# Two loops over expert tiles on one core: PE's first loop and the whole second loop written out tile by tile, expert words loaded in another place, and the normalised tile in four buffers

## Chip, cores and metric

The kernel runs on one core of a Trainium2 chip. The metric is the device time of one execution in microseconds. Before the change three runs took 1453.41, 1460.14 and 1460.08 us, median 1460.08.

## What is computed

The reference is a small network on 4096 tokens of 256 features, in four stages, each followed by a layer norm over the sum with its input: a state-space mixer, a mixture of 16 experts with the best four of each token, an attention with a strided pattern, and a mixture of 16 experts with the best two. The change touches the two mixtures. Cut to what they compute:

```python
# first mixture, for every token and each of its 4 experts e
h = silu(xt @ gate_e.T) * (xt @ up_e.T)          # 128 wide each
y += weight[token, e] * (h @ w2[e].T)
# second mixture, for every token and each of its 2 experts e
h = x @ W1[e] + b1[e]                            # 256 wide
h = (h - mean(h)) * rsqrt(var(h) + 1e-5) * g1[e] + be1[e]
h = gelu(h)
y += weight[token, e] * (h @ W2[e] + b2[e])
```

All arithmetic is in float32, the bias `b2` is added as three bfloat16 rows times ones.

## The kernel before

A stage ahead of each mixture sorts the tokens by expert into tiles of 128 slots, so that one tile belongs to one expert: 144 tiles in the first mixture (`SLOTS0`), 80 in the second (`SLOTS1`). The expert of each tile stands in `tile_exp`, one row of 32-bit words with six experts of four bits in each, and two words for every eight tiles.

`experts0` is the first loop over tiles, `experts1` the second. Both are software pipelines. POOL gathers the 128 rows of a tile from memory into one of eight `xg` buffers. PE transposes them (`pX`), an engine copies them to `xT`, PE multiplies by the expert's first weights (`pH`), the hidden tile is worked on, transposed (`pHT`), copied to `hT`, multiplied by the second weights (`pY`), scaled by the token's weight (`wcol`) into `yo`, and stored. The weights of all 16 experts lie on the core, and the expert is only a register that is added to an address.

In `experts0` a step of PE holds the transposes of tile s (L762), the first product of tile s-1 (L773), the transpose of tile s-2 (L780) and the second product of tile s-3 (L787). DVE copies `xT` (L829) and `wcol` (L834) and forms `hh` (L839). ACT forms `sg` (L803), `hT` (L808) and `yo` (L813), and SP stores `yo` from two buffers (L743).

In `experts1` a step of PE holds the transposes of tile s (L2282), the first product of s-1 (L2292), the transposes of the normalised tile s-7 (L2302), and bias and second product of s-9 (L2309, L2311). ACT copies `xT` (L2328), applies gelu with the expert's scale and bias to tile s-8 (L2339) and forms `yo` of tile s-10 (L2347). DVE does in one step, in this order: the normalised tile `hn` of s-6 (L2389) into one of two buffers, `wcol` of s-4 (L2398), `hb = pH + b1` of s-1 (L2404), its statistics (L2406, L2408), and after every fourth tile the inverse root of four variances in small dependent operations, half of them in one step (`root_begun`, L2367 to L2363) and half in the next (`root_ended`). POOL scatters `yo` (L2263) 14 tiles behind its gathers (L2258), in one program.

What sets the order: each engine has its own program, and the function `steps` (L433) writes it. It writes out the first steps, puts eight steps into a hardware loop (`Fori`, its counter and branch are at L441), and writes out the last ones. Inside the loop the tile number is a register, so the thresholds of waits are computed in registers. The class `Experts` (L660) loads the two words of an eight-tile group with `value_load` (L674), which the profile shows as TENSOR_LOAD with register operations and a SEQ_ASSERT behind it: one word ahead of step 0's first product, the other behind step 1's. In `experts1` PE and DVE hold two such readers (`new`, `old`), for tiles of this group and of the one before:

```python
    if on(1):
        ...
        e = new.of(q, 1)
    ...
    new.after(h, q)
    old.after(h, q)
```

In the profile an engine's name with a q (PEldq, DVEq) is its sequencer, which runs the loads, branches and register operations and hands the others on.

## Time and profile before

| what | value |
|---|---|
| median of three runs | 1460.08 us |
| the profiled execution's own time | 1463.15 us |
| its span, first to last instruction | 1461.3 us |
| mean granted TensorE clock | 0.883 |
| PE busy | 1153.2 us (79%) |
| DVE busy | 928.3 us (64%) |
| ACT busy | 564.4 us (39%) |
| POOL busy | 565.1 us (39%) |
| first loop, first transpose to last `yo` | 389.5 to 649.3 us |
| second loop, first transpose to last `yo` | 1137.7 to 1397.1 us |

The profile is of one execution, and the shares are means over the whole span. The two loops are each about 260 us of it, one after the other with other stages between, so each is to be read by its own stretch. A group's idle time is what its engine stood still just ahead of it, with the one that ended it; "issue" means that the profile shows nothing that was waited for.

### The profile page before, as it was taken

To read this page: it belongs to the slowest core of one execution; us is meant where nothing else is said; L and a number is where in the kernel's file an instruction comes from. 1 tells how busy PE (TensorE), PEld (TensorE's weight loads), DVE (VectorE), ACT (ScalarE), POOL (GpSimd) and SP (SyncE) were. 2 spreads that over 40 slices of the span, in tenths; PEclk is the share of its full clock that TensorE was granted. 3 is DMA by queue.
4 is the path that set the end of the run, shared out by engine and by line. 5 is a ranking of instruction groups with operands and counts; after the bars stand their busy time and mean duration, and the time that the engine had idled before them with its cause. 6 is when DMAs were issued, how large, how long until landed. Compare 5 with 4: busy or idle time off the path is not lost. (4 is left out here: it accounts for less than half of the span.)

```text
span 1461.3 us, 24114 instructions
## 1 busy us (share of the span) xinstructions
PE 1153.2 (79%) x4693; PEld 742.0 (51%) x4694; DVE 928.3 (64%) x2778; ACT 564.4 (39%) x1389; POOL 565.1 (39%) x581
## 2 busy tenths in 40 slices
PE   7999938967899999967788979864973788888820
PEld 3434317954577778754343434422651566666510
DVE  4667646747644444425798869394769566667637
ACT  3554445423545555532222210002653254545413
POOL 0000021101355555527777252073540466666422
PEclk9999968968699999988898999977985799999955
DMA  5000030146155555555444231400661232323253
GB/s 190 1 0 0 0 118 29 46 137 214 50 158 160 152 155 156 154 127 204 128 139 127 65 69 7 131 0 19 183 203 22 58 94 83 94 85 93 66 214 152
DMA packets 111093, 149.19 MB, mean 102 GB/s; under 512 B 37327, under 2 KB 90927, under 8 KB 110143
## 3 DMA queue, kind: packets, MB, share of 16 engines
q1 hardware_dynamic: 90306, 90.13, 19.0%
q0 software_dynamic: 20736, 58.49, 14.8%
q8 instruction: 19, 0.31, 0.1%
q14 instruction: 32, 0.26, 0.1%
HBM read 100.49 MB, written 48.08 MB: 102 GB/s over the span
## 5 line engine op out<-in xcount | busy, mean ns | idle before, releaser
L736 POOL DMA_INDIRECT e_xg<-x_d,slot_tok x144 | 136.2, 946 | 136.7 <-DVE e_wcol L834 100.0
L773 PE MATMUL e_pH<-R,e_xT 128*128 x576 | 151.9, 387 | 8.0 <-issue 7.6
L1341 POOL DMA_INDIRECT R<-y_d,slot_of x128 | 124.2, 970 | 63.6 <-issue 38.1
L2258 POOL DMA_INDIRECT e_xg<-x_d,slot_tok x80 | 77.3, 966 | 103.5 <-DVE e_wcol L2398 55.6
L773 PEld LDWEIGHTS e_pH<-R,e_xT 128*128 128x128 f32 x576 | 99.3, 193 | 20.4 <-issue 12.6
L2292 PE MATMUL e_pH<-R,e_xT 128*128 x320 | 88.4, 401 | 13.5 <-DVE e_hb L2404 7.7
L839 DVE TENSOR_TENSOR e_hh<-e_sg,e_pH 128x128 f32<-128x128 f32 x144 | 41.5, 288 | 88.3 <-ACT e_sg L803 88.2
L829 DVE COPY e_xT<-e_pX 128x256 f32<-128x256 f32 x144 | 61.1, 425 | 52.8 <-PE e_pX L762 51.3
L2263 POOL DMA_INDIRECT y_d<-e_yo,slot_dst x80 | 79.1, 989 | 39.0 <-issue 21.0
L2311 PE MATMUL e_pY<-R,e_hT 128*128 x320 | 94.1, 418 | 0.0
L787 PE MATMUL e_pY<-R,e_hT 128*128 x288 | 87.7, 387 | 0.4 <-issue 0.2
L427 POOL TENSOR_TENSOR mx_y_rs<-mx_y_var,half 128x32 f32<-128x32 f32 x1 | 5.4, 5433 | 205.8 <-DVE mx_y_var L418 205.8
L813 ACT ACTIVATE e_yo<-e_pY,e_wcol 128x256 f32<-128x256 f32 x144 | 68.3, 474 | 37.5 <-PE e_pY L787 17.7
L803 ACT ACTIVATE e_sg<-e_pH 128x128 f32<-128x128 f32 x144 | 39.9, 277 | 96.6 <-PE e_pH L773 96.5
L2339 ACT ACTIVATE e_hT<-e_pHT,be,g 128x128 f32<-128x128 f32 x160 | 64.6, 454 | 26.8 <-issue 19.1
L2328 ACT ACTIVATE e_xT<-e_pX 128x256 f32<-128x256 f32 x80 | 30.7, 384 | 113.0 <-PE e_pX L2282 113.0
L238 PE MATMUL mx_pA<-x,mx_w_in 128*128 x128 | 61.6, 637 | 14.2 <-ACT mx_work L306 8.0
L1507 PE MATMUL c_pQ<-w_qkv,c_lhs 128*128 128x512 f32 x128 | 71.4, 685 | 0.5 <-ACT c_lhs L1553 0.5
L2292 PEld LDWEIGHTS e_pH<-R,e_xT 128*128 128x128 f32 x320 | 57.4, 200 | 21.9 <-issue 16.9
L1845 POOL TENSOR_TENSOR R<-w_qkv,x 128x256 f32<-128x256 f32 (+1 forms) x20 | 36.0, 1837 | 73.6 <-DVEq L2023 73.6
L2311 PEld LDWEIGHTS e_pY<-R,e_hT 128*128 128x128 f32 x320 | 56.3, 196 | 14.8 <-issue 1.1
L1795 PE MATMUL at_bank<-R,ident_sb 128*128 128x256 f32 x128 | 55.8, 609 | 8.9 <-DVE R L1856 6.4
(373 smaller groups left out, 2677.6 us busy)
## 6 DMA issues: line engine op xcount, KB each, us to landing
y_d<-e_yo SPq DMA_DIRECT2D x144, 128.0 KB
R<-in_W SPq DMA_DIRECT2D x32, 256.0 KB
R<-y_d SPq DMA_DIRECT2D x16, 512.0 KB, 8.8
x<-in_x SPq DMA_DIRECT2D x1, 4096.0 KB, 14.0
x_d<-mx_work SPq DMA_DIRECT2D x8, 512.0 KB, 3.0
x<-x_d SPq DMA_DIRECT2D x8, 512.0 KB, 8.2
R<-in_w13T SPq DMA_DIRECT2D x1, 4096.0 KB, 17.0
R<-in_rope SPq DMA_DIRECT2D x4, 1024.0 KB, 11.1
```

Source lines behind the costliest of these rows:

```text
L238: mm = pe.matmul(ring[n % 2][:, :], w_in[:, k, m * P:(m + 1) * P], xin[:, k, bass.ds(b * L + g * 512, 512)], start=k == 0, stop=k == KD - 1)
L736: pool.indirect_dma_start(xg[t % 8][:, :], None, T["x1_d"], bass.IndirectOffsetOnAxis(ap=T["slot_tok"][:, t:t + 1], axis=0)).then_inc(x_in ...
L773: mm = pe.matmul(pH[r][:, 0:D], xT[r][:, k, :], w, start=k == 0, stop=k == KD - 1)
L787: pe.matmul(pY[r][:, 0:D], hT[r][:, :], w, start=True, stop=True).then_inc(y_full, 1)
L813: act.activation(yo[r][:, :], pY[r][:, 0:D], ACT.Identity, scale=wcol[(q - 3) % 8][:, :]).then_inc(y_done, 1)
L1341: pool.indirect_dma_start(yg[t % RING][:, k * D:(k + 1) * D], None, T["y_d"], bass.IndirectOffsetOnAxis(ap=T["slot_of"][:, t, k:k + 1], ax ...
L1507: mm = pe.matmul(pQ[u % 2][:, :], lhs[u % 2][:, k, :], w[:, k, 0:2 * D], start=False, stop=k == KD - 1)
L2258: pool.indirect_dma_start(xg[s % 8][:, :], None, T["x3_d"], bass.IndirectOffsetOnAxis(ap=T["slot_tok"][:, s:s + 1], axis=0)).then_inc(x_in ...
L2263: pool.indirect_dma_start(T["y_d"], bass.IndirectOffsetOnAxis(ap=T["slot_dst"][:, t:t + 1], axis=0), yo[t % YO][:, :], None).then_inc(y_st ...
L2292: mm = pe.matmul(pH[r][:, 0:D], xT[r][:, k, :], row(w1[:, :, k, :], e), start=k == 0, stop=k == KD - 1)
L2311: mm = pe.matmul(pY[r][:, 0:D], hT[r][:, k, :], row(w2[:, :, k, :], e), start=False, stop=k == KD - 1)
L2339: ins = act.activation(hT[r][:, k, :], pHT[r][:, k * P:(k + 1) * P], ACT.Gelu, scale=g1[:, k, bass.ds(e, 1)], bias=be1[:, k, bass.ds(e, 1)])
```

## The change

`written_out` writes every step of a program out, with the tile number a constant. PE's program of `experts0` and the programs of PE, ACT and DVE of `experts1` use it; DVE, ACT and SP of `experts0` keep their hardware loops and their `Experts`. A new class `Ahead` keeps each word in a register of its own and loads it once: the word of tile s+1 at the end of step s on PE, of tile s at the end of step s on DVE, that of the next tile behind gelu on ACT. In `experts1` `hn` has four buffers for two and `wcol` sixteen for eight; PE transposes the normalised tile one step later (s-8), its second product is one step later (s-10), ACT's gelu and `yo` are one step later (s-9, s-11), and POOL scatters 15 tiles behind. DVE's `hn` waits for the transposes of the tile four back, where it waited for that of two back.

```diff
--- before.py
+++ after.py
+def written_out(n, depth, unroll, body):
+    for s in range(n + depth):
+        body(s, s // unroll, s % unroll, lambda k: 0 <= s - k < n)
...
+class Ahead:
+
+
+    def __init__(self, eng, T, n):
+        self.eng, self.words, self.n, self.loaded = eng, T["tile_exp"], n, {}
+
+    def place(self, t):
+        j = t % 8 + Experts.BACK
+        return 2 * (t // 8) + j // Experts.IN, j % Experts.IN
+
+    def fetch(self, t):
+        if t < self.n and self.place(t)[0] not in self.loaded:
+            i = self.place(t)[0]
+            self.loaded[i] = self.eng.value_load(self.words[0:1, i:i + 1], min_val=0, max_val=E_ ** Experts.IN - 1)
+
+    def of(self, t):
+        i, j = self.place(t)
+        return (self.loaded[i] >> (4 * j)) & (E_ - 1)
...
@@ -751,7 +776,8 @@
                 pe.sem_inc(ht_full, 2)
                 pe.sem_inc(y_full, 2)
                 pe.wait_ge(T["w0_in"], T["w0_n"])
-                experts = Experts(pe, T, n)
+                experts = Ahead(pe, T, n)
+                experts.fetch(0)
 
                 def body(s, h, q, on):
                     if on(0):
@@ -762,17 +788,15 @@
                             mm = pe.transpose(pX[q % 2][:, k * P:(k + 1) * P], xg[q][:, k * P:(k + 1) * P],
                                               ident[:, :])
                         mm.then_inc(xT_full, 1)
-                    experts.before(h, q)
                     if on(1):
                         t, r = s - 1, (q - 1) % 2
-                        e = experts.of(q, 1)
+                        e = experts.of(t)
                         pe.wait_ge(xT_done, t + 3)
                         pe.wait_ge(hh_done, t + 1)
                         for k in range(KD):
                             w = w13[:, bass.ds(e, 1), k, :].rearrange("p a n -> p (a n)")
                             mm = pe.matmul(pH[r][:, 0:D], xT[r][:, k, :], w, start=k == 0, stop=k == KD - 1)
                         mm.then_inc(h_full, 1)
-                    experts.after(h, q)
                     if on(2):
                         t, r = s - 2, q % 2
                         pe.wait_ge(hh_done, t + 3)
@@ -780,12 +804,13 @@
                         pe.transpose(pHT[r][:, 0:P], hh[r][:, :], ident[:, :]).then_inc(ht_full, 1)
                     if on(3):
                         t, r = s - 3, (q - 3) % 2
-                        e = experts.of(q, 3)
+                        e = experts.of(t)
                         pe.wait_ge(ht_done, t + 3)
                         pe.wait_ge(y_done, t + 7)
                         w = w2[:, bass.ds(e, 1), :].rearrange("p a n -> p (a n)")
                         pe.matmul(pY[r][:, 0:D], hT[r][:, :], w, start=True, stop=True).then_inc(y_full, 1)
-                steps(pe, n, 3, 8, body)
+                    experts.fetch(s + 1)
+                written_out(n, 3, 8, body)
...
@@ -2222,16 +2242,16 @@
 
 
 def experts1(nc, T, n, pre):
-    HB, YO, LAG = 8, 4, 14
+    HB, YO, LAG = 8, 4, 15
     with ExitStack() as ctx:
         S = Sems(nc, ctx, pre)
         sb = lambda name, shape, dt=F32: ctx.enter_context(nc.sbuf_tensor(pre + name, shape, dt))
         xg = [sb(f"xg{i}", [P, D + E_]) for i in range(8)]
-        wcol = [sb(f"wcol{i}", [P, 1]) for i in range(8)]
+        wcol = [sb(f"wcol{i}", [P, 1]) for i in range(16)]
         ones3 = sb("ones3", [3, P], BF16)
         xT = [sb(f"xT{i}", [P, KD, P]) for i in range(2)]
         hb = [sb(f"hb{i}", [P, D]) for i in range(HB)]
-        hn = [sb(f"hn{i}", [P, D]) for i in range(2)]
+        hn = [sb(f"hn{i}", [P, D]) for i in range(4)]
         hT = [sb(f"hT{i}", [P, KD, P]) for i in range(2)]
         yo = [sb(f"yo{i}", [P, D]) for i in range(YO)]
         st = [sb(f"st{i}", [P, 6]) for i in range(2)]
@@ -2272,7 +2292,8 @@
                 pe.sem_inc(y_full, 2)
                 pe.wait_ge(T["w1_in"], T["w1_n"])
                 pe.wait_ge(ones_done, 1)
-                new, old = Experts(pe, T, n), Experts(pe, T, n, 1)
+                experts = Ahead(pe, T, n)
+                experts.fetch(0)
 
                 def body(s, h, q, on):
                     if on(0):
@@ -2281,29 +2302,25 @@
                         for k in range(KD):
                             mm = pe.transpose(pX[q % 2][:, k * P:(k + 1) * P], xg[q][:, k * P:(k + 1) * P], ident[:, :])
                         mm.then_inc(xT_full, 1)
-                    new.before(h, q)
-                    old.before(h, q)
                     if on(1):
                         t, r = s - 1, (q - 1) % 2
-                        e = new.of(q, 1)
+                        e = experts.of(t)
                         pe.wait_ge(xT_done, t + 3)
                         pe.wait_ge(hb_done, t + 1)
                         for k in range(KD):
                             mm = pe.matmul(pH[r][:, 0:D], xT[r][:, k, :], row(w1[:, :, k, :], e),
                                            start=k == 0, stop=k == KD - 1)
                         mm.then_inc(h_full, 1)
-                    new.after(h, q)
-                    old.after(h, q)
-                    if on(7):
-                        t, r = s - 7, (q - 7) % 2
+                    if on(8):
+                        t, r = s - 8, q % 2
                         pe.wait_ge(hn_done, t + 3)
                         pe.wait_ge(hT_done, t + 1)
                         for k in range(KD):
-                            mm = pe.transpose(pHT[r][:, k * P:(k + 1) * P], hn[r][:, k * P:(k + 1) * P], ident[:, :])
+                            mm = pe.transpose(pHT[r][:, k * P:(k + 1) * P], hn[q % 4][:, k * P:(k + 1) * P], ident[:, :])
                         mm.then_inc(hT_full, 1)
-                    if on(9):
-                        t, r = s - 9, (q - 9) % 2
-                        e = old.of(q, 1)
+                    if on(10):
+                        t, r = s - 10, q % 2
+                        e = experts.of(t)
                         pe.wait_ge(hT_done, t + 3)
                         pe.wait_ge(y_done, t + YO - 1)
                         pe.matmul(pY[r][:, 0:D], ones3[:, :], row(b2, e), start=True, stop=False)
@@ -2311,7 +2328,8 @@
                             mm = pe.matmul(pY[r][:, 0:D], hT[r][:, k, :], row(w2[:, :, k, :], e),
                                            start=False, stop=k == KD - 1)
                         mm.then_inc(y_full, 1)
-                steps(pe, n, 9, 8, body)
+                    experts.fetch(s + 1)
+                written_out(n, 10, 8, body)
 
             @block.scalar
             def _(act):
@@ -2319,7 +2337,8 @@
                 act.sem_inc(hT_done, 2)
                 act.sem_inc(y_done, YO)
                 act.wait_ge(T["w1_in"], T["w1_n"])
-                old = Experts(act, T, n, 1)
+                experts = Ahead(act, T, n)
+                experts.fetch(0)
 
                 def body(s, h, q, on):
                     if on(0):
@@ -2327,11 +2346,9 @@
                         act.wait_ge(h_full, s + 1)
                         act.activation(xT[q % 2][:, :, :].rearrange("p k n -> p (k n)"), pX[q % 2][:, 0:D],
                                        ACT.Identity).then_inc(xT_done, 1)
-                    old.before(h, q)
-                    old.after(h, q)
-                    if on(8):
-                        t, r = s - 8, q % 2
-                        e = old.of(q, 0)
+                    if on(9):
+                        t, r = s - 9, (q - 9) % 2
+                        e = experts.of(t)
                         act.wait_ge(hT_full, t + 3)
                         act.wait_ge(y_full, t + 1)
                         hold(act, T)
@@ -2339,14 +2356,15 @@
                             ins = act.activation(hT[r][:, k, :], pHT[r][:, k * P:(k + 1) * P], ACT.Gelu,
                                                  scale=g1[:, k, bass.ds(e, 1)], bias=be1[:, k, bass.ds(e, 1)])
                         ins.then_inc(hT_done, 1)
-                    if on(10):
-                        t, r = s - 10, (q - 10) % 4
+                        experts.fetch(t + 1)
+                    if on(11):
+                        t, r = s - 11, (q - 11) % 4
                         act.wait_ge(y_full, t + 3)
-                        if not isinstance(t, int) or t >= YO:
-                            act.wait_ge(y_stored[r], (h * 2 + (q - 10) // 4) * 16)
+                        if t >= YO:
+                            act.wait_ge(y_stored[r], t // YO * 16)
                         act.activation(yo[r][:, :], pY[r % 2][:, 0:D], ACT.Identity,
-                                       scale=wcol[(q - 10) % 8][:, :]).then_inc(y_done, 1)
-                steps(act, n, 10, 8, body)
+                                       scale=wcol[(q - 11) % 16][:, :]).then_inc(y_done, 1)
+                written_out(n, 11, 16, body)
 
             @block.vector
             def _(dve):
@@ -2354,7 +2372,8 @@
                 dve.sem_inc(hn_done, 2)
                 dve.memset(ones3[:, :], 1.0).then_inc(ones_done, 1)
                 dve.wait_ge(T["w1_in"], T["w1_n"])
-                new, old = Experts(dve, T, n), Experts(dve, T, n, 1)
+                experts = Ahead(dve, T, n)
+                experts.fetch(0)
 
                 def refine(own, j):
                     own.step(dve.scalar_tensor_tensor(out=part[j][:, :], in0=rs[j][:, :], scalar=-0.5, in1=rs[j][:, :],
@@ -2378,28 +2397,25 @@
                     own.close()
 
                 def body(s, h, q, on):
-                    new.before(h, q)
-                    old.before(h, q)
-                    new.after(h, q)
-                    old.after(h, q)
                     if on(6):
                         t, r = s - 6, (q - 6) % 8
-                        dve.wait_ge(root_sem, (h * 2 + (q - 6) // 4 + 1) * 12)
-                        dve.wait_ge(hT_full, t + 1)
-                        dve.tensor_scalar(hn[r % 2][:, :], hb[r][:, :], mv[:, r, 0:1], rs[r // 4][:, r % 4:r % 4 + 1],
+                        dve.wait_ge(root_sem, (t // 4 + 1) * 12)
+                        if t >= 2:
+                            dve.wait_ge(hT_full, t - 1)
+                        dve.tensor_scalar(hn[r % 4][:, :], hb[r][:, :], mv[:, r, 0:1], rs[r // 4][:, r % 4:r % 4 + 1],
                                           ALU.subtract, ALU.mult).then_inc(hn_done, 1)
                     if on(4):
                         t, r = s - 4, (q - 4) % 8
-                        e = new.of(q, 4)
-                        if not isinstance(t, int) or t >= 8:
-                            dve.wait_ge(y_done, t + YO - 7)
+                        e = experts.of(t)
+                        if t >= 16:
+                            dve.wait_ge(y_done, t + YO - 15)
                         dve.wait_ge(xT_full, t + 1)
                         hold(dve, T)
-                        dve.tensor_copy(wcol[r][:, :], xg[r][:, bass.ds(D + e, 1)]).then_inc(w_done, 1)
+                        dve.tensor_copy(wcol[t % 16][:, :], xg[r][:, bass.ds(D + e, 1)]).then_inc(w_done, 1)
                     if on(1):
                         t, r = s - 1, (q - 1) % 8
                         own = Chain(dve, own_sem, t, 2)
-                        e = new.of(q, 1)
+                        e = experts.of(t)
                         dve.wait_ge(h_full, t + 3)
                         dve.tensor_tensor(hb[r][:, :], pH[r % 2][:, 0:D], row(b1, e), ALU.add).then_inc(hb_done, 1)
                         dve.wait_ge(hb_done, t + 3)
@@ -2408,10 +2424,11 @@
                         own.step(dve.bn_aggr(mv[:, r, :], st[r % 2][:, :]))
                         own.close()
                         if r % 4 == 3:
-                            root_begun(Chain(dve, root_sem, h * 2 + (q - 4) // 4, 12), r // 4)
+                            root_begun(Chain(dve, root_sem, t // 4, 12), r // 4)
                     if on(2) and q % 4 == 1:
-                        root_ended(Chain(dve, root_sem, h * 2 + (q - 5) // 4, 12), (q - 2) % 8 // 4)
-                steps(dve, n, 6, 8, body)
+                        root_ended(Chain(dve, root_sem, (s - 2) // 4, 12), (q - 2) % 8 // 4)
+                    experts.fetch(s)
+                written_out(n, 6, 8, body)
 
 
 def combine1(nc, T, out_rows, pre):
```

Two places show how the instructions stand. The first is PE's program of the first loop at the head of an eight-tile group; TENSOR_LOAD with the ISA rows around it is one `value_load`, REGISTER_ALU and ISA the sequencer's register work. Before:

```order
L762 MATMUL e0_pX0<-ident_sb,e0_xg0 128x128 x2
L674 ISA
L674 TENSOR_LOAD tile_exp
L674 ISA x2
L769 REGISTER_ALU
L773 REGISTER_ALU x2
L773 ISA
L773 MATMUL e0_pH1<-R,e0_xT1 128x256
```

Now:

```order
L811 MATMUL e0_pY0<-R,e0_hT0 128x256
L725 TENSOR_LOAD tile_exp
L725 ISA x2
L788 MATMUL e0_pX0<-ident_sb,e0_xg0 128x128 x2
L798 REGISTER_ALU x2
L798 ISA
L798 MATMUL e0_pH1<-R,e0_xT1 128x256
```

The load has moved from between the transposes and the product that needs its word to ahead of the transposes, and the register operations for the waits are gone.

The second is DVE's program of the second loop, where the first half of a root ends and the next step begins. Before:

```order
L2363 SCALAR_TENSOR_TENSOR e1_rs1<-e1_part1,e1_rs1 128x4
L674 ISA
L674 TENSOR_LOAD tile_exp
L674 ISA x3
L674 TENSOR_LOAD tile_exp
L674 ISA x2
L2388 REGISTER_ALU
L2389 TENSOR_SCALAR e1_hn1<-e1_hb3,e1_mv,e1_rs0 128x256
L2395 REGISTER_ALU
L2396 REGISTER_ALU
L2398 REGISTER_ALU x2
L2398 ISA
```

Now:

```order
L2382 SCALAR_TENSOR_TENSOR e1_rs1<-e1_part1,e1_rs1 128x4
L725 TENSOR_LOAD tile_exp
L725 ISA x2
L2405 TENSOR_SCALAR e1_hn3<-e1_hb3,e1_mv,e1_rs0 128x256
L2414 ISA
L2414 COPY e1_wcol5<-e1_xg5 128x1
```

One load stands where two stood, `hn` goes to the fourth buffer for the second, and five register operations between the load and `wcol` are gone.

## Rows read from the trace of the kernel before

**Rows 1.** By stretch: length; busy PE, PEld, DVE, ACT, POOL; clock, DMA share, GB/s

```profile
400.00:640.00 240.00, 231.23 (x1230) 188.13 (x1229) 112.07 (x410) 124.76 (x410) 125.58 (x134) 1.00 0.54 153
1179.00:1370.00 191.00, 169.21 (x819) 122.41 (x818) 129.80 (x500) 96.90 (x252) 122.13 (x125) 1.00 0.30 89
```

**Rows 2.** Timeline of PE, first loop: start, us, operation, idle before

```profile
502.17 0.38 PE L762 MATMUL e_pX<-ident_sb,e_xg 128*128 128x128 f32 x2
...
506.31 0.38 PE L762 MATMUL e_pX<-ident_sb,e_xg 128*128 128x128 f32 x2
...
516.07 0.38 PE L762 MATMUL e_pX<-ident_sb,e_xg 128*128 128x128 f32 x2
```

**Rows 3.** Waits of PE's weight loads, 400 to 640 us: total, times, longest

```profile
PEld e_pH L773 <- issue: 12.2, 18, 1.2
PEld e_pY L787 <- issue: 5.4, 18, 0.4
```

**Rows 4.** PE's sequencer: all its loads (L674), one branch (L441), min/median/max ns

```profile
L674 PEldq TENSOR_LOAD <-tile_exp x81: 296/302/498, 389.5 to 1393.5; - x81
...
L441 PEldq COMPARE_BRANCH  x1: 208/208/208, 501.2 to 501.2; - x1
```

**Rows 5.** Timeline of DVE, first loop, at the same loop's head

```profile
502.13 0.29 DVE L839 TENSOR_TENSOR e_hh<-e_sg,e_pH 128x128 f32<-128x128 f32 x1 [0.65 <-ACT e_sg L803]
503.41 0.42 DVE L829 COPY e_xT<-e_pX 128x256 f32<-128x256 f32 x1 [0.99 <-PE e_pX L762]
```

**Rows 6.** Timeline of PE, second loop, and PE's waits there, 1190 to 1360 us

```profile
1251.57 0.38 PE L2282 MATMUL e_pX<-ident_sb,e_xg 128*128 128x128 f32 x2
...
1273.32 0.38 PE L2282 MATMUL e_pX<-ident_sb,e_xg 128*128 128x128 f32 x2
...
1275.89 0.38 PE L2282 MATMUL e_pX<-ident_sb,e_xg 128*128 128x128 f32 x2
...
PE e_pHT L2302 <- DVE e_hn L2389: 9.9, 14, 0.9
```

**Rows 7.** Timeline of DVE, second loop; one register operation of its sequencer

```profile
1260.12 0.41 DVE L2389 TENSOR_SCALAR e_hn<-e_hb,e_mv,e_rs 128x256 f32<-128x256 f32 x1 [1.40 <-issue]
...
1267.44 0.62 DVE L2389 TENSOR_SCALAR e_hn<-e_hb,e_mv,e_rs 128x256 f32<-128x256 f32 x1
...
1270.48 0.41 DVE L2389 TENSOR_SCALAR e_hn<-e_hb,e_mv,e_rs 128x256 f32<-128x256 f32 x1
...
1275.72 0.41 DVE L2389 TENSOR_SCALAR e_hn<-e_hb,e_mv,e_rs 128x256 f32<-128x256 f32 x1
...
1279.68 0.41 DVE L2389 TENSOR_SCALAR e_hn<-e_hb,e_mv,e_rs 128x256 f32<-128x256 f32 x1 [2.11 <-PE e_pHT L2302]
...
L2403 DVEq ALU_OP  x56: 40/42/45, 1191.0 to 1357.9; - x56
```

**Rows 8.** Timeline of POOL, second loop

```profile
1265.70 0.99 POOL L2263 DMA_INDIRECT y_d<-e_yo,slot_dst  x1 [0.30 <-issue]
...
1268.27 0.99 POOL L2263 DMA_INDIRECT y_d<-e_yo,slot_dst  x1 [0.30 <-issue]
```

**Rows 9.** Second loop's first full steps: busy time by stretch

```profile
1153.20:1179.10 25.90, 23.24 (x101) 17.12 (x101) 17.72 (x69) 12.69 (x31) 12.95 (x14) 0.85 0.24 66
```

**Rows 10.** Second loop's end: timeline of PE, then ACT's last outputs

```profile
1375.08 0.38 PE L2302 MATMUL e_pHT<-ident_sb,e_hn 128*128 128x128 f32 x2
...
1376.77 0.44 PE L2302 MATMUL e_pHT<-ident_sb,e_hn 128*128 128x128 f32 x2
...
1381.20 0.44 PE L2302 MATMUL e_pHT<-ident_sb,e_hn 128*128 128x128 f32 x2 [2.69 <-DVE e_hn L2389]
...
L2347 ACT ACTIVATE e_yo<-e_pY,e_wcol x80: 470/472/482, 1161.3 to 1397.1; 128x256 f32<-128x256 f32 x80
```

**Rows 11.** Code loading, 1137 to 1190 us: queue, packets, MB; PE's issue waits there

```profile
q8 instruction: 3, 0.05, 0.4%
...
PE e_pH L2292 <- issue: 0.3, 1, 0.3
```

## The prediction

> **What bounds the kernel now.** I read the busy time by stretch first, then the timelines of the two loops, because shares over the whole span mix stages. The first loop (400 to 640 us) has PE busy 231.2 of 240 us at full clock; in the second PE is busy 169.2 of 191 us and DVE 129.8, POOL 122.1, so something there stops PE now and then [rows 1].
>
> In the first loop a group of eight tiles takes 13.90 us from transposes to transposes (502.17 to 516.07). Six of its steps take 9.76 us, 1.627 each; the other two take 4.14 instead of 3.25 [rows 2]. So a group loses 0.88 us. What is idle ahead of PE's weight loads there is put down to "issue": 12.2 us at the first product and 5.4 at the second one, 18 times each, once a group [rows 3]. The places are those of the two `value_load`s, and at the first also of the branch. On the sequencer a TENSOR_LOAD takes 0.302 us and the branch 0.208, with register operations around each [rows 4]. PE does not lack data, it lacks instructions.
>
> In the second loop the group takes 24.32 us (1251.57 to 1275.89), while an undisturbed step takes 2.57 (1273.32 to 1275.89), so PE alone would need 20.6. PE waits for `hn` 14 times, 9.9 us in all [rows 6]. DVE sets this pace. From 1260.12 to 1275.72 it runs six steps in 15.60 us. The seventh starts at 1275.72 and the eighth at 1279.68, 3.96 later, of which 2.11 are idle. That row calls them a wait for PE's transposes, but the loop's branch and two loads lie there; ahead of the step at 1260.12 lie 1.40 us idle, two more loads [rows 7]. The loads and the branch are 3.51 of DVE's 24.32 us, and the rest is 20.8.
>
> POOL's scatters run at 2.57 us a tile when nothing holds them (1265.70 to 1268.27, only 0.30 us ahead of each) [rows 8]. It is PE's own pace, so POOL is a floor too, but no higher one.
>
> The sum is made against the profiled execution's 1463.15 us; the median of the runs is 3.07 lower, at 1460.08.
>
> **The first loop, PE written out.** Removed: the branch, the thresholds computed in registers, and the wait of a product for the load right ahead of it. Kept: two loads a group, 36 in all, each now with a step of products between it and its use. The 0.88 us a group is what can be won, over 17 groups 15.0 us. The loads still take sequencer time. The second one, which stands alone now, costs 0.3 us of idle weight loads (5.4 over 18 [rows 3]) although load and register work take over 0.5 us, so most of such a load is already hidden by products that are queued. With fewer register operations to do I take the rest as hidden as well.
>
> But DVE keeps its loop here. At its head it copies `xT` at 503.41, while the transposes of 502.17 were done after 0.38, at 502.55 [rows 2, 5]: 0.86 late, for its own branch and load. The copy ends at 503.83. PE's product of that tile would now be due one step and its own transposes later, at 502.17 + 1.63 + 0.1 = 503.9, and its registers are only worked out once the copy is there, which I estimate at 0.3 us. So about 0.2 to 0.3 us of stall come in at each head, which PE's own stall has covered until now. That leaves 0.88 - 0.25 - 0.1 for the unsure rest, 0.53 us a group, times 17: **-9 us**. Bounds: nothing if DVE's head takes the whole of it, -15 if none of it shows.
>
> **The second loop, its middle.** DVE: of four loads a group two go (the second reader), and so does the branch. From 3.51 us two loads remain, half of the gaps of four without the branch: 1.40. In the order of instructions 20 register operations of a group between `hn`, `wcol` and `hb` go as well (REGISTER_ALU at L2387, L2388, L2395, L2396, L2398 and L2403), and those of the root's chain, which ran beside it. One takes 0.042 us [rows 7]; if all 20 lie in DVE's path they give 0.8 us, and up to 1.8 if the sequencer needs as long again between two (estimate). DVE then needs 20.8 + 1.4 - 0.8 = 21.4 or 20.4 us. PE needs 8 x 2.57 = 20.6; its own loads lie in steps that hold 1 us more of products than the first loop's and are hidden. I take 20.8 us a group, just above PE's floor. The deeper buffers belong to this: a step with half a root is long (1267.44 to 1270.48, 3.04 us) against an ordinary one (3.96 - 2.11 = 1.85, the seventh) [rows 7], and with `hn` one step further ahead of its transposes, PE rides over the long ones. From step 16 to the last transposes are 63 steps: (24.32 - 20.8) x 63/8 = **-27.5 us**. Bounds: PE's floor gives (24.32 - 20.57) x 63/8 = -29.5; DVE at 21.9, with two loads fully in its path beside everything else and 0.3 won on registers, gives -19.
>
> The buffers alone I cost at nothing: without the shorter DVE program the mean pace would stay DVE's.
>
> **Its start and end.** The first eight full steps take 25.9 us at a mean granted clock of 0.85, a mixture of 1.2 and 2.4 GHz [rows 9]. The same DVE time goes: **-4 us**, between 0 and -6. Behind the last product of L2292 only short steps are left, 1.7 us each (1375.08 to 1376.77); then PE stands 2.69 us for `hn` and the last output comes at 1397.1 [rows 10]. With `hn` made a step earlier and four buffers, from 1376.77 on are left seven steps of 1.7, two without transposes of 1.4 and an output, 15.2 us for 20.3; with 1.4 more from the shorter step ahead, and one step more of depth already counted: **-6.5 us**, between -3 and -8.
>
> **Sum:** 9 + 27.5 + 4 + 6.5 = 47 us, 1463.15 to 1416; against the median 1413.
>
> **The rivals.** *DVE stays the bound of the second loop.* For it: beside those two idle times DVE's rows leave no gap to PE. Against it: the register operations that go. A group at 21.9 gives -19, with a start of -3, an end of -6 and the first loop's -9: 37 us, 1423.
>
> *The loads take longer.* 81 of them on PE have a median of 0.302 us and a longest of 0.498 [rows 4]. Were all as long as the longest, 20 of DVE's second loop and 36 of PE's first would cost 0.2 us more each, 11 us together: 1424. The median speaks against it. The Trainium skill ("DMA: Bandwidth & Descriptors", section "Latency and other measured facts") gives tensor_load a floor of about 600 ns. By that figure each would cost 0.3 us more, 17 us in all, and the time would be 1430; the trace does not agree, its longest load is shorter.
>
> *DVE's loop head takes over in the first loop.* For it: the late copy above. Then a group stays at 13.8 to 13.9 and the 9 us do not come: 1422. Both rivals together: 1432.
>
> *Both loops at PE's floor.* 15 + 29.5 + 5 + 7 = 56 us, 1404.
>
> *Slower, by code loading.* A written-out program is read from memory block by block; a loop that stays on the core is not. In 1137 to 1190 us, 16 written-out steps and the loop's first rounds, queue q8 brought three blocks [rows 11]. At that rate, three for 16 to 20 steps, 90 steps of the second loop are about 15 blocks, and 147 steps of the first, with 9 products for 13, about 16, some 30 in all. If PE stood at each block's end, 47/30 = 1.6 us a block would eat the whole gain; at 2 us the time would be 1460.08 - 47 + 60 = 1473. Against it: in the same stretch PE's idle time by "issue" is 0.3 us for three blocks [rows 11], which at 0.1 a block is 3 us of 30 blocks. The Trainium skill ("Runtime: NRT & Kernel Launch", section "Instruction fetch mechanics") says that the sequencer fetches the next 16 KiB block while it executes this one, so that a crossing is mostly hidden; by this rule the rival gives nothing, and the trace agrees as far as it goes.
>
> *It does not do what it says.* If the queued products hid nothing more than now and DVE's loads stayed, the time would stay within 0.5%. The order of instructions speaks against it: the loads have moved and half of DVE's are gone.
>
> **How the numbers follow.** Forecast 1413: 0.48. The loads take longer, 1424: 0.02. Both at PE's floor, 1404: 0.18. DVE's bound, 1423: 0.14. Loop head, 1422 (or with the former 1432): 0.10. Slower by code loading: 0.04. No difference: 0.04. The cases from 1404 to 1432 hold 0.92; the unsure start and end widen the lower side to 1401, the upper stays at 1432. A measurement of this kernel can tell about 0.5%, 7.3 us, from no change. Faster by more than that 0.92, within it 0.04, slower 0.04.
>
> **What would show it.** In the first loop: groups of 13.3 to 13.4 us, no idle at the second product, and at a group's second step a short wait for `xT`. In the second: groups of 20.6 to 21.0, hardly a wait of PE for `hn`, DVE with one gap of about 0.7 us where two of 1.4 and 2.1 stood, POOL with 0.3 us ahead of each instruction throughout, a last output 15 us behind the transposes of step 81. Q8 with some 30 blocks in the loops and no stall of a microsecond at them. I am wrong if a group of the second loop takes over 21.5 us, if one of the first takes over 13.7, or if PE has idle times by issue at block ends.

## The result and the profile after

The changed kernel takes 1412.5 us (median of 4 executions, 1411.0 to 1416.4) against 1460.1 for the kernel before beside it: a ratio of 0.9688, 95% interval 0.9659 to 0.9717, faster. That is 41 to 50 us by the interval; 47 were forecast, the time as 1413. The profiled execution took 1413.6 us with a span of 1411.4, so the two traces differ by 49.9 us.

Divided at the transposes of each loop's first tile and at each loop's last output, this is: 2.4 us in the stages ahead of the first loop, 5.8 in it (260.3 to 254.5), 2.4 between the loops, 38.8 in the second (259.9 to 221.1), 0.5 behind it. The change doesn't touch the three stretches outside the loops. In the executions below, none of which changes it, the one between the loops took 482 to 491 us. So these 5.3 us are not counted as a gain, and a difference of 5 us in a total can come from these stretches alone.

Busy time of the kernel after by stretch, columns as in [rows 1]:

```profile
400.00:620.00 220.00, 218.04 (x1161) 177.34 (x1160) 105.04 (x386) 115.74 (x384) 122.39 (x131) 1.00 0.57 159
1164.00:1327.00 163.00, 162.60 (x817) 124.37 (x815) 127.73 (x499) 96.39 (x252) 122.38 (x125) 1.00 0.36 105
```

PE is now busy 99.1% and 99.8% of these stretches, where it was 96.3% and 88.6%. Timeline of PE in the first loop, one group, and of DVE at the group's head:

```profile
496.91 0.38 PE L788 MATMUL e_pX<-ident_sb,e_xg 128*128 128x128 f32 x2
498.54 0.38 PE L788 MATMUL e_pX<-ident_sb,e_xg 128*128 128x128 f32 x2
500.43 0.27 PE L788 MATMUL e_pX<-ident_sb,e_xg 128*128 128x128 f32 x1
...
510.32 0.38 PE L788 MATMUL e_pX<-ident_sb,e_xg 128*128 128x128 f32 x2
```

```profile
498.17 0.42 DVE L854 COPY e_xT<-e_pX 128x256 f32<-128x256 f32 x1 [1.00 <-PE e_pH L798]
...
499.63 0.42 DVE L854 COPY e_xT<-e_pX 128x256 f32<-128x256 f32 x1 [0.58 <-issue]
```

The group takes 13.41 us for 13.90 [rows 2]. Of the 0.4 us that are left over eight steps of 1.63, 0.26 lie at its second step (1.89), where DVE's copies are late: the one of 498.17 starts 0.9 us behind the end of its transposes. But not all groups are like this. From tile 0 on the 17 whole groups take 15.35, 13.52, 13.38, 13.39, 13.35, 13.37, 13.36, 14.09, 13.41, 13.52, 13.53, 13.79, 14.52, 13.32, 15.05, 13.49 and 14.27 us. A group over 13.7 was one of the prediction's own signs of being wrong, and six of these 17 are over it; the very first one was in the kernel before too (14.96). ScalarE's waits, 387 to 642 us, show what is new (total, times, longest):

```profile
ACT e_yo L838 <- DMA y_d<-e_yo: 33.6, 37, 2.4
ACT e_yo L838 <- PE e_pY L811: 11.3, 53, 1.8
```

In the kernel before, 389 to 650 us, the same wait for the stores of y took 14.9 us, 15 times:

```profile
ACT e_yo L813 <- DMA y_d<-e_yo: 14.9, 15, 2.8
```

Timeline of ScalarE in the group of the kernel after that took 15.05 us:

```profile
576.03 0.47 ACT L838 ACTIVATE e_yo<-e_pY,e_wcol 128x256 f32<-128x256 f32 x1 [0.18 <-PE e_pY L811]
578.04 0.47 ACT L838 ACTIVATE e_yo<-e_pY,e_wcol 128x256 f32<-128x256 f32 x1 [0.56 <-DMA y_d<-e_yo]
581.55 0.47 ACT L838 ACTIVATE e_yo<-e_pY,e_wcol 128x256 f32<-128x256 f32 x1 [2.44 <-DMA y_d<-e_yo]
```

The output of 581.55 needs the buffer that was written at 576.03, two tiles back, and its store landed 5 us later. ScalarE stands in order, so its next Silu is late too, then DVE's `hh`, then PE.

The second loop: PE's transposes at the start of groups and around one late step, and DVE's program there:

```profile
1169.16 0.38 PE L2303 MATMUL e_pX<-ident_sb,e_xg 128*128 128x128 f32 x2
...
1184.60 0.38 PE L2303 MATMUL e_pX<-ident_sb,e_xg 128*128 128x128 f32 x2
...
1205.19 0.38 PE L2303 MATMUL e_pX<-ident_sb,e_xg 128*128 128x128 f32 x2
...
1251.51 0.38 PE L2303 MATMUL e_pX<-ident_sb,e_xg 128*128 128x128 f32 x2
...
1256.65 0.38 PE L2303 MATMUL e_pX<-ident_sb,e_xg 128*128 128x128 f32 x2
...
1257.08 0.69 PE L2311 MATMUL e_pH<-R,e_xT 128*128 x2
...
1259.54 0.38 PE L2303 MATMUL e_pX<-ident_sb,e_xg 128*128 128x128 f32 x2
```

```profile
1172.39 0.66 DVE L2405 TENSOR_SCALAR e_hn<-e_hb,e_mv,e_rs 128x256 f32<-128x256 f32 x1
...
1252.60 0.41 DVE L2405 TENSOR_SCALAR e_hn<-e_hb,e_mv,e_rs 128x256 f32<-128x256 f32 x1 [0.92 <-DVE e_rs L2382]
...
1255.67 0.41 DVE L2405 TENSOR_SCALAR e_hn<-e_hb,e_mv,e_rs 128x256 f32<-128x256 f32 x1
...
1256.22 0.42 DVE L2420 TENSOR_TENSOR e_hb<-e_pH,b 128x256 f32<-128x256 f32 x1
...
1258.18 0.59 DVE L2405 TENSOR_SCALAR e_hn<-e_hb,e_mv,e_rs 128x256 f32<-128x256 f32 x1 [0.75 <-DVE e_mv L2424]
```

A group takes 20.59 us (1184.60 to 1205.19) four times, PE's floor, and 21.03 in the mean from step 48 on. DVE is the slower one all along: in the same step of a group its `hn` starts 3.23 us behind PE's transposes at step 18 (1169.16, 1172.39) and 4.16 behind at step 50 (1251.51, 1255.67). As long as this lag grows, PE goes at its own pace; 0.93 us in four groups put DVE's at 20.82. Then, by the times, DVE frees a buffer of `pH` too late: its `hb` ends at 1256.64, PE's product starts at 1257.08, and the step takes 2.89 instead of 2.57. (The profile names no releaser for this product; that it is `hb` is read from the times.) From there PE goes with DVE. Why the two together then take 21.03 and not 20.82 is not shown. In e5 and e7 below, whose second loop is the same, groups take 20.7 to 20.9 us from step 24 on, and the middle of the loop comes out as long. DVE's two loads a group stand as gaps of 0.92 and 0.75 us.

The last output ends 14.9 us behind the transposes of step 81, where the prediction had 15:

```profile
1333.23 0.38 PE L2319 MATMUL e_pHT<-ident_sb,e_hn 128*128 128x128 f32 x2
...
1347.66 0.47 ACT L2365 ACTIVATE e_yo<-e_pY,e_wcol 128x256 f32<-128x256 f32 x1 [1.12 <-PE e_pY L2328]
```

### The profile page after: what moved, and what is told of

It reads as the page before. It is cut to its first block and busy times, and to the rows that moved or that the text cites. A ratio compares the mean times of both kernels' runs of the same rounds, so it can differ in the third digit from the quotient of the medians.

```text
span 1411.4 us, 22751 instructions
## 1 busy us (share of the span) xinstructions
PE 1138.7 (81%) x4693; PEld 737.6 (52%) x4693; DVE 917.2 (65%) x2778; ACT 562.8 (40%) x1388; POOL 574.4 (41%) x581
## 5 line engine op out<-in xcount | busy, mean ns | idle before, releaser
L761 POOL DMA_INDIRECT e_xg<-x_d,slot_tok x144 | 136.3, 947 | 133.3 <-DVE e_wcol L859 96.3
L798 PEld LDWEIGHTS e_pH<-R,e_xT 128*128 128x128 f32 x576 | 99.3, 192 | 14.9 <-issue 6.3
L2283 POOL DMA_INDIRECT y_d<-e_yo,slot_dst x80 | 79.0, 987 | 30.5 <-issue 20.7
L2328 PE MATMUL e_pY<-R,e_hT 128*128 x320 | 90.4, 405 | 0.0
L811 PE MATMUL e_pY<-R,e_hT 128*128 x288 | 86.8, 383 | 0.0
L828 ACT ACTIVATE e_sg<-e_pH 128x128 f32<-128x128 f32 x144 | 39.9, 277 | 80.4 <-PE e_pH L798 80.2
L788 PE MATMUL e_pX<-ident_sb,e_xg 128*128 128x128 f32 x288 | 56.3, 278 | 7.2 <-DMA e_xg<-x_d,slot_tok 6.3
L2328 PEld LDWEIGHTS e_pY<-R,e_hT 128*128 128x128 f32 x320 | 54.2, 189 | 13.7
```

Source lines behind the costliest of these rows:

```text
L761: pool.indirect_dma_start(xg[t % 8][:, :], None, T["x1_d"], bass.IndirectOffsetOnAxis(ap=T["slot_tok"][:, t:t + 1], axis=0)).then_inc(x_in ...
L798: mm = pe.matmul(pH[r][:, 0:D], xT[r][:, k, :], w, start=k == 0, stop=k == KD - 1)
L811: pe.matmul(pY[r][:, 0:D], hT[r][:, :], w, start=True, stop=True).then_inc(y_full, 1)
L2283: pool.indirect_dma_start(T["y_d"], bass.IndirectOffsetOnAxis(ap=T["slot_dst"][:, t:t + 1], axis=0), yo[t % YO][:, :], None).then_inc(y_st ...
L2328: mm = pe.matmul(pY[r][:, 0:D], hT[r][:, k, :], row(w2[:, :, k, :], e), start=False, stop=k == KD - 1)
```

## The experiments

Stretches of the traces, us, all read in the same way (start: first transposes to those of step 16; middle: step 16 to step 79; end: from there to the last output):

| kernel | first loop | second: start | middle | end |
|---|---|---|---|---|
| before | 260.3 | 41.4 | 191.5 | 27.0 |
| after | 254.5 | 37.0 | 163.9 | 20.3 |
| e1 first loop only | 254.8 | 41.2 | 191.2 | 24.0 |
| e2 second loop only | 259.8 | 37.6 | 163.4 | 20.3 |
| e3 buffers, all looped | 258.9 | 39.9 | 192.1 | 24.4 |
| e4 DVE looped | 252.3 | 40.0 | 192.1 | 24.2 |
| e5 DVE of loop 1 | 249.6 | 36.7 | 163.7 | 20.4 |
| e6 four `yo` | 246.7 | 36.9 | 163.5 | 20.2 |
| e7 both | 242.1 | 36.8 | 163.3 | 20.3 |
| e8 load moved | 241.8 | 36.9 | 163.9 | 20.1 |
| e9 two `hn` | 253.4 | 37.6 | 164.0 | 19.4 |
| e10 loads on DVE | 253.2 | 38.2 | 175.7 | 21.9 |
| e11 loads on PE | 255.3 | 36.9 | 164.0 | 20.1 |
| e12 loads in place | 251.9 | 37.4 | 163.7 | 20.2 |

Each row is one execution. The first loop of after stands unchanged in e1, e4, e9 and e10 too: it took 252.3 to 254.8 us, and after's own 254.5 lies near the upper end. A difference of 2 to 3 us in that column is not told from this spread.

### e1, e2: each loop alone

e1 is the kernel before with the new PE program of `experts0`; e2 is the kernel after with the old one:

```
-                experts = Experts(pe, T, n)
+                experts = Ahead(pe, T, n)
-                steps(pe, n, 3, 8, body)
+                written_out(n, 3, 8, body)
```

> Only PE's program of the first loop is written out with its loads ahead; the second loop is as before. Theory (two parts that add): the first loop gives 6 to 8 us (from the first transposes to the last output 259.8 us before, about 254 here), so 1460.1 to 1453, ratio 0.995; groups of 13.35 us in the middle, a few of 14 to 15, and ScalarE waits for the stores of y over 30 us in all. The second loop stays at 24.3 us a group. Rival (the gain of the whole change lies in the second loop alone, the first one gives back what it wins): 1459 to 1461. Rival (code loading costs something in a written-out loop): groups above 13.6 us throughout.

> The whole change of the second loop, and the first loop as before. Theory: the second loop gives 38 to 39 us by itself, 1460.1 to 1421, ratio 0.973; the first loop stays at groups of 13.90 us. Rival (the two parts share a gain, or code blocks of both compete): more than 1426 or less than 1416.

e1: 1449.5 us, ratio 0.9945 (0.9928 to 0.9962), 5.5 to 10.5 us. e2: 1422.1, ratio 0.9753 (0.9735 to 0.9770), 33.5 to 38.6 us. Their sum, 44, is that of the whole change (45.5 by its ratio) within these intervals: the parts add. e1's trace also has the unchanged second loop once more, and there it ends in 24.0 us, not 27.0, with the same single wait of 2.6 us for `hn`. So 3 of the 6.7 us that the traces of before and after differ by in the end are not the change's: 41.2 + 191.2 + 24.0 to 221.1 is 35.3 us, by e2's ratio it is 36.

What differs between these two ends is the granted clock. The ends of before, e1 and after, with columns as in [rows 1], and the stretch of before at the lower clock:

```profile
1370.50:1397.10 26.60, 22.28 (x78) 13.71 (x75) 9.22 (x38) 11.30 (x30) 9.72 (x11) 0.81 0.13 47
1357.50:1381.50 24.00, 19.17 (x77) 12.03 (x75) 9.15 (x38) 11.79 (x30) 10.03 (x11) 0.93 0.16 56
1327.80:1348.20 20.40, 19.10 (x85) 12.09 (x82) 9.60 (x42) 13.14 (x33) 11.03 (x12) 1.00 0.22 76
1383.00:1393.30 10.30, 10.30 (x27) 6.51 (x28) 1.22 (x4) 4.69 (x12) 3.14 (x4) 0.50 0.11 38
```

In the kernel before, 10.2 us of the end ran at the lower level, 1.2 GHz, where a step takes 2.75 us, against 1.49 and 1.78 in e1 at the full 2.4 GHz. Transposes of `hn`, two steps in before and three in e1:

```profile
1385.58 0.63 PE L2302 MATMUL e_pHT<-ident_sb,e_hn 128*128 128x128 f32 x2
...
1388.33 0.64 PE L2302 MATMUL e_pHT<-ident_sb,e_hn 128*128 128x128 f32 x2
```

```profile
1372.72 0.38 PE L2322 MATMUL e_pHT<-ident_sb,e_hn 128*128 128x128 f32 x2
...
1374.21 0.38 PE L2322 MATMUL e_pHT<-ident_sb,e_hn 128*128 128x128 f32 x2
...
1375.99 0.38 PE L2322 MATMUL e_pHT<-ident_sb,e_hn 128*128 128x128 f32 x2
```

e1, e3 and e4 have 3.4 us at the lower level in their end. In all four traces with DVE's old program PE had stood 2.5 to 2.8 us for `hn` just before. In the ten with its new program PE stands at most 0.9 us there, and the end keeps the full clock.

### e3, e4: buffers without DVE's new program

e3 is the kernel before with the depth alone; e4 is the kernel after with DVE's loop of the second loop as before:

```
 e3 (experts1; the gelu, the output and the scatter likewise)
-        hn = [sb(f"hn{i}", [P, D]) for i in range(2)]
+        hn = [sb(f"hn{i}", [P, D]) for i in range(4)]
-                    if on(7):
-                        t, r = s - 7, (q - 7) % 2
+                    if on(8):
+                        t, r = s - 8, q % 2
-                        dve.wait_ge(hT_full, t + 1)
+                        if not isinstance(t, int) or t >= 2:
+                            dve.wait_ge(hT_full, t - 1)
 e4 (DVE of experts1, from after)
-                experts = Ahead(dve, T, n)
+                new, old = Experts(dve, T, n), Experts(dve, T, n, 1)
-                written_out(n, 6, 8, body)
+                steps(dve, n, 6, 8, body)
```

> Before, with hn in four buffers and PE's transposes, the gelu, the output and the scatter one step later each, but every engine in its loop with the loads where they were. Theory (DVE's program sets the mean pace): buffers alone give at most the jitter, 24.0 to 24.4 us a group, 0 to -3 us in the middle, the end longer or shorter by 2 us: 1457 to 1461. Rival (the depth is what the second loop gained from, because PE waited for hn): a group of 22 us or less, 1440 or less.

> After, but DVE's program of the second loop in its loop as before, with four loads and a branch a group (wcol in eight buffers again); PE and ACT stay written out, hn has four buffers. Theory (DVE's loads, branch and register work were the bound): a group goes back to 23.8 to 24.3 us, and the time to 1444 to 1450. Rival (PE's loads and branch in the second loop were the bound, DVE's wait was only their echo): a group of 21 to 22 us, 1414 to 1422.

e3: 1456.6 us, ratio 0.9986 (0.9972 to 0.9999), at most 4 us, and its start is 1.5 us shorter, where the outputs begin a step later. e4: 1451.3, ratio 0.9965 (0.9945 to 0.9985), 1 us above the range that was expected. Its first loop is the new one and gives 8 us in the trace, as much as the whole interval allows, so nothing is left for the second. Both have groups of 24.4 us in the mean. PE's waits in e3, 1176 to 1340 us:

```profile
PE e_pH L2317 <- DVE e_hb L2430: 12.2, 8, 1.7
PE e_pH L2317 <- ACT e_xT L2353: 3.4, 5, 0.7
```

The wait for `hn` has gone [rows 6], and one for `hb` of the same engine stands in its place: with the buffers the name of the wait changed and the pace did not. And writing out PE and ScalarE in the second loop gives nothing while DVE loops.

### e5 to e8: what is left in the first loop, and a version that beats both

```
 e5, e7, e8 (DVE of experts0)
-                experts = Experts(dve, T, n)
+                experts = Ahead(dve, T, n)
-                steps(dve, n, 3, 8, body)
+                    experts.fetch(s + 1)
+                written_out(n, 3, 8, body)
 e6, e7, e8 (experts0; SyncE and ScalarE likewise)
-        yo = [sb(f"yo{i}", [P, D]) for i in range(2)]
+        yo = [sb(f"yo{i}", [P, D]) for i in range(4)]
-                        act.wait_ge(y_stored[r], (h * 4 + (q - 3) // 2 + 1) * 16)
+                        act.wait_ge(y_stored[(q - 3) % 4], (h * 2 + (q - 3) // 4 + 1) * 16)
 e8 (DVE of experts1)
-                    experts.fetch(s)
+                    experts.fetch(s + 2 if q == 6 else s)
```

> After, and DVE's program of the first loop written out too, with its loads one step ahead (two a group). Theory (what is left of the stall at a group's first two steps, 0.27 and 0.1 us over 3.25 for two steps, and again 0.26 and 0.1 half way on, is DVE's late xT behind its branch and loads): a group goes from 13.37 to 13.0 to 13.15 us and the time 3 to 5 us below after, 1408, ratio 0.965. Rival (it is PE's own load and register work): the group stays at 13.35 and the time at 1412. Rival (a third long written-out program fetches its code over the same DMA engines as the stores, which then come later): more waits for the stores and up to 5 us slower than after.

> After, with the first loop's output tile yo in four buffers in place of two, each with its own semaphore, nothing else. Theory (the groups of 13.7 to 14.3 us and the end of the first loop, 4.14 and 5.43 for two steps, come from ScalarE waiting for the store of the tile two back, 33.6 us in all): ScalarE's waits for the stores go to nearly nothing, the extra over 13.37 a group goes, about 3.5 us in the middle and 2 to 3 at the end: 1406 to 1408, ratio 0.963. Rival (the long groups come from PE's code blocks or the gathers): they stay, 1411 to 1413.

> E5 and e6 together. Theory (two independent terms of the first loop): the gains add, 1402 to 1404, ratio 0.960, groups of 13.0 to 13.15 us without exceptions. Rival (the faster one of the two gives way to the other's wait): no better than the better one of the two.

> E7, and in the second loop one of DVE's two loads a group moved from the step with the begun root (step 0 of a group) to step 6, which has no root. Theory (from 1246 us on PE loses 0.3 to 0.6 us a group where DVE frees the product's buffer late, since load and root lie in steps that follow one another): groups of 20.59 to the end, 1 to 2 us more than e7: 1401 to 1403, ratio 0.959. Rival (the late groups come from something else, as ScalarE or memory traffic): the same groups of 20.9 to 21.2, no gain over e7.

e5: 1407.9 us, ratio 0.9671 (0.9653 to 0.9690). e6: 1405.3, 0.9647 (0.9631 to 0.9664). e7: 1402.7, 0.9624 (0.9607 to 0.9642). e8: 1402.6, 0.9629 (0.9610 to 0.9647). Against after, the first loop gives 4.9, 7.8, 12.4 and 12.7 us: the two terms add, as 4.9 + 7.8. In e6 ScalarE's wait for stores is gone altogether, no group between 415 and 600 us takes over 13.5, and the end of the loop is short too, which it was not in the kernel before either: e6 gave more than was expected of it. ScalarE had waited 14.9 us for stores already then, 9.7 of them behind 605 us. A group of e7, timeline of PE, and its busy time:

```profile
493.26 0.38 PE L788 MATMUL e_pX<-ident_sb,e_xg 128*128 128x128 f32 x2
...
506.32 0.38 PE L788 MATMUL e_pX<-ident_sb,e_xg 128*128 128x128 f32 x2
```

```profile
400.00:620.00 220.00, 219.66 (x1209) 184.75 (x1208) 108.67 (x403) 123.62 (x403) 123.80 (x131) 1.00 0.61 165
```

13.06 us are eight steps of 1.63: PE's floor. Not all of e7's groups reach it: beside the first one, three of the 17 take 13.36 to 13.42 us. e8's theory fell: its middle is 163.9 us, e7's 163.3. This fits the lag above: DVE's work for a group counts, not the step in which its load lies.

e6 also speaks of code loading. Queues of instructions in its stretch 400 to 620 us (packets, MB, share):

```profile
q8 instruction: 14, 0.23, 0.5%
q14 instruction: 3, 0.02, 0.0%
```

Q8 is taken for PE's queue, since with PE in its loop it brought one block in 400 to 640 us. That makes fourteen blocks for PE's written-out program, with PE busy 219.8 of the 220 us. The Trainium skill ("Runtime: NRT & Kernel Launch", section "Instruction fetch mechanics") says that the next block is fetched while this one is executed and a crossing is mostly hidden; by that rule, this trace agrees.

### e9: two buffers of `hn`, everything else as after

```
-        hn = [sb(f"hn{i}", [P, D]) for i in range(4)]
+        hn = [sb(f"hn{i}", [P, D]) for i in range(2)]
-                    if on(8):
-                        t, r = s - 8, q % 2
+                    if on(7):
+                        t, r = s - 7, (q - 7) % 2
-                        if t >= 2:
-                            dve.wait_ge(hT_full, t - 1)
+                        dve.wait_ge(hT_full, t + 1)
```

> After, with hn in two buffers again and PE's transposes, the gelu, the output and the scatter one step earlier, as before; loads ahead and written-out programs stay. Theory (DVE's mean pace counts, and in after its hn starts 1.6 to 4.4 us behind the transposes of the same step; with two buffers PE needs it at 3.4 at the latest): PE waits for hn from the start of the loop and goes at DVE's own pace, 20.85 to 21.1 us a group, where after has 20.59 in its first half; 1 to 3 us longer in the middle, a step of 1.4 shorter at the end: 1411 to 1415. Rival (the buffers carry part of the gain, since PE cannot ride over the steps with a root): groups of 21.5 us or more, 1418 or more.

1411.3 us, ratio 0.9689 (0.9664 to 0.9715), the second loop 221.1 us as in after. PE waits for `hn`, but little, 1163 to 1327 us:

```profile
PE e_pHT L2319 <- DVE e_hn L2404: 0.3, 2, 0.2
```

So the four buffers give nothing in either direction, with the old DVE program (e3) or the new. That PE would wait from the start of the loop was wrong: the four groups from step 16 on take 20.6 us in the mean.

### e10, e11, e12: what a load costs, and where

```
 e10 (DVE of experts1)
                     experts.fetch(s)
+                    if q in (3, 6):
+                        dve.value_load(experts.words[0:1, 2 * (n // 8):2 * (n // 8) + 1], min_val=0, max_val=E_ ** Experts.IN - 1)
 e11 (PE of both loops)
                     experts.fetch(s + 1)
+                    if q in (2, 4, 6):
+                        pe.value_load(experts.words[0:1, 0:1], min_val=0, max_val=E_ ** Experts.IN - 1)
 e12 (PE of experts0)
+                        experts.fetch(t)
                         e = experts.of(t)
                         pe.wait_ge(xT_done, t + 3)
...
-                    experts.fetch(s + 1)
```

> After, with two more loads a group in DVE's program of the second loop (steps 3 and 6), whose values nothing uses: what a load costs DVE. Theory (the sequencer issues nothing during a load, its own 0.3 us and the steps around it; DVE is at its bound of 20.85): 0.6 to 0.9 us a load, so a group of 22.2 to 22.6 us, 11 to 14 us over 8 groups: 1423 to 1427. Rival (the load runs beside the operation that was issued last, and hides): 20.6 to 21.2, under 1415.

> After, with three more loads a group in PE's programs of both loops (ends of steps 2, 4 and 6), whose values nothing uses. Theory (a load that has a step of queued products ahead of its use is hidden): the second loop's groups stay at 20.6 to 21.2; in the first loop, whose steps are 1.63 us, 0.1 to 0.15 us a load, so 0.3 to 0.45 a group; together 5 to 8 us: 1418 to 1421. Rival (all hidden): 1411 to 1414. Rival (each costs its 0.3 us or more): 1430 or more.

> After, but PE's loads of the first loop stand where they stood before, right ahead of the product that uses the word, in a program that is written out: the branch is gone, the loads are not ahead. Theory (of the 0.88 us a group, 0.3 is the second load, 0.55 to 0.6 the first load and the branch; writing out takes the branch and register work, the place of the loads the rest): groups of 13.5 to 13.7 us, 1415 to 1418. Rival (the place of the loads does nothing, the branch was all): 13.37, 1412. Rival (the branch was nothing, the loads all): 13.9, 1421.

e10: 1430.3 us, ratio 0.9814 (0.9785 to 0.9843), 3 us above the expected range. Timeline of PE, one group of 22.4 us:

```profile
1209.40 0.38 PE L2303 MATMUL e_pX<-ident_sb,e_xg 128*128 128x128 f32 x2
...
1231.80 0.38 PE L2303 MATMUL e_pX<-ident_sb,e_xg 128*128 128x128 f32 x2
```

The middle is 11.9 us longer over 63 steps, 1.50 a group, 0.75 a load; start and end are longer by 1.2 and 1.6 as well, which the expectation had left out. DVE's waits, 1165 to 1330 us:

```profile
DVE e_hn L2405 <- DVE e_mv L2424: 17.1, 23, 0.9
```

The sequencer's own rows of the kernel after say what the 0.75 consist of (min/median/max ns):

```profile
L725 DVEq TENSOR_LOAD <-tile_exp x20: 299/304/556, 1123.7 to 1320.7; - x20
L725 DVEq FUSED_REGOPS  x20: 190/190/190, 1124.1 to 1321.0; - x20
L725 DVEq SEQ_ASSERT  x20: 23/23/33, 1124.3 to 1321.2; - x20
```

0.30 for the load, 0.19 and 0.02 for what follows it, and the rest lies between them. The load itself takes half of the 600 ns that the Trainium skill ("DMA: Bandwidth & Descriptors", section "Latency and other measured facts") gives as its floor; what it costs an engine that sets the pace, with all that comes with it, is above that figure.

e11: 1418.6 us, ratio 0.9724 (0.9695 to 0.9754), which doesn't tell it from after. The loops say more: 254.5 to 255.3 and 221.1 to 221.0 us for 55 more loads in the first and 33 in the second. On PE, with a step of products queued, a load costs nothing that can be seen in the second loop. In the first it costs at most 3 us for all 55, under 0.06 us each, as 255.3 stands against 252.3 to 254.8. The theory for the first loop, that its short steps would show 0.1 to 0.15 us a load, is not borne out. The profiled execution is 9 us longer than after's, and 8 of them lie in stretches where nothing was changed, 5.8 between the loops and 2.4 ahead of the first.

e12: 1415.1 us, ratio 0.9701 (0.9672 to 0.9729), also not to be told from after; its first loop takes 251.9 us, 2.6 less than after's and just below the spread. Timeline of PE:

```profile
485.33 0.38 PE L787 MATMUL e_pX<-ident_sb,e_xg 128*128 128x128 f32 x2
...
498.62 0.38 PE L787 MATMUL e_pX<-ident_sb,e_xg 128*128 128x128 f32 x2
```

13.29 us, with a load right ahead of the product that uses it. The loads are not in the very steps of before, though: there they stood in steps 0 and 1 of a group, the second behind its product, and here in steps 1 and 3. The one at step 1 meets DVE's late copy, which stretches that step to 1.89 in after as well, so only the one at step 3 shows by itself that a load ahead of its product costs nothing. No run has the loads in steps 0 and 1 without the branch. The theory that part of the 0.88 us was that the loads stood right ahead of their use fell; the rival holds.

## Why the prediction was right, and where it was not

**The second loop** gave what was forecast by the forecast mechanism. Middle: -27.5 expected, -27.6 measured (-27.3 against e1), 20.8 us a group in the mean. The number was argued as a value between PE's floor of 20.6 and DVE's 20.4 to 21.4, and that is how it runs: PE at 20.59 while DVE's lag grows, the two together at 21.0 afterwards. Of the 3.5 us a group that DVE lost, e10 gives 1.5 to the two loads. The other 2.0 are left by difference for the branch and the register operations; no run takes these apart. Start: -4 expected, -4.4 and -3.8 (after and e2, against before). But not all of it is DVE's time, as was argued: the step of depth alone shortens the start by 1.5 in e3, and taking it out of after lengthens it by 0.7 and shortens the end by 0.8 (e9). The buffers were costed at nothing in the total, and e3 and e9 show nothing there. One sign was wrong: DVE was to show one gap of 0.7 us, and it shows two, 0.92 and 0.75, as it must with two loads; the sum itself had 1.40 for both. POOL too was to have 0.3 us ahead of each instruction, and 15 of its gathers waited for `wcol`, 6.7 us in all.

**The end** was over-sized. -6.5 expected and -6.7 between the two traces, but against the same old code in e1 it is -3.8. The new end was right, 14.9 us for 15. The 20.3 us that it was set against, from 1376.77 on [rows 10], were the step that failed: they were taken for steps' work, and 10.2 us of them ran at the lower clock, with steps of 2.75 us. e1, e3 and e4 with 3.4 us at that level agree on 24.0 to 24.4. The prediction read no clock in this stretch. That its number was met between the two profiled executions is luck.

**The first loop** was over-sized too, -9 for -5.8 (-5.5 in e1). The ordinary group came out as forecast, 13.35 to 13.41, and so did the late `xT` at its second step. Two steps of the working failed. The first is the term of 17 groups times 0.53 us: it took every group for an ordinary one, and never asked what else had been covered by PE's pause. It was the turnaround of `yo`'s two buffers. Over steps 16 to 128 the ordinary group's gain of 0.55 is 7.7 us, 3.6 came. With four buffers, in e6, 7.7 came. The second is the reading of the pause itself: the rows that put idle time at both loads [rows 3] were read as in good part the price of the loads, and e12 shows no price for loads right ahead of their products once the branch is gone. That the second weight load stood still in before because PE's queued work had not been refilled since the branch would fit, but no run shows it. Of the 0.88 us a group, 0.5 to 0.6 was PE's branch with its register work, which no run takes apart, and 0.3 the loop head of DVE (e5: 13.02 to 13.17 where nothing else disturbs).

**The rivals.** DVE as the bound of the second loop holds in its second half, at 21.0 and not at the rival's 21.9. DVE's loop head in the first loop does cost, a third of the 0.88 and not all of it. Both loops at PE's floor came in no run: e7's two further edits bring the first loop to it in most groups, and the second stays at 20.8 in the mean. Slower loads: the median stayed at 0.30, though one of PE's loads took 0.615. Code loading: q8 brought 27 blocks in the two loops for the 30 that were estimated, and q14, the other queue of instructions, 24 of half that size; e6 ran over 14 of them without a pause.

**The sum**, 47 us, came out at 45.5 by the ratio with 41 us in the loops by the traces: -35.3 and -5.8. It was 6 too high in two terms, and 5.3 us of unchanged stages made the profiled execution look as if it had not been. Both 41 and 45.5 lie within the interval of 41 to 50. Where the 4 us between them lie is not shown, and that the median came out within 1 us of 1413 is in part luck.

## What to carry to other kernels

An idle time marked "issue" ahead of the instruction behind a load need not be the load's: take the branch away, leave a load right ahead of its use, and see whether the time is gone. Before an old stretch is compared with steps counted at full clock, read its granted clock. Before a pause of the bounding engine is booked as a gain, look for every other engine's turnaround that fits into it, the stores of an output buffer above all: here two output buffers kept 7.8 of 13.6 us from coming, which four let through. On the engine that set the pace a register load cost 0.75 us, on the one with products queued nothing that could be seen; and more buffers between two engines whose mean paces differ change which wait is named, not the time.

## What the runs showed of the hardware

- A branch at the head of PE's loop, with the register operations around it, together cost PE 0.5 to 0.6 us of a group (e12 against before), though its own record is 0.208 us [rows 4].
- A load on DVE costs 0.75 us of its time for a record of 0.30; three more a group on PE cost nothing in the second loop and under 0.06 us each in the first (e10, e11).
- A store of 128 KB from an output buffer was waited for 37 times in the kernel after, 0.9 us each in the mean; one had landed only by 581.55, 5 us after its buffer was written (576.03 and 0.47), with gathers at work at the same time.
- Two engines 1% apart in pace (20.59 and 20.82 us a group) ran from step 16 to step 50 before the faster one was late by the slower (after).
- Behind 2.5 to 2.8 us in which PE stood, the end of the second loop ran 3.4 to 10.2 us at the lower clock, in all four traces with that pause; the ten without it kept the full clock there. A step of the same work took 2.75 us at the lower level and 1.49 to 1.78 at the higher.
